# Row writes and value copies moved from VectorE to ScalarE in a projection stage, up-projection moved by one step in product keys

## The edit

In product keys the gate product of a pair (`leave`) is taken in the next pair's step, after that step's search for the largest (`best`), and the up-projection (`up`) ahead of the next pair's summing of the products; the addition to the residual comes after `mark`. In the projection stage ScalarE writes the normalised rows into `rows` by a scale and a bias for each row (`rstd` and `shift` = -mean * rstd), and TensorE turns them from there; the tile `xn` and the copy `keep` are gone. ScalarE also copies the value products and the logits, without a bias. The value's bias is multiplied by Wo in the routing stage and added to the output bias, and the router's bias is added to all logits there. TensorE's loop over the blocks is written out.

```diff
@@ -785,6 +785,15 @@
                                                     weights.keys[:], start=True, stop=True)
                     last.then_inc(sc_ok, 1)
 
+                def up(n):
+                    pe.wait_ge(gw_ok, n + 2)
+                    pe.wait_ge(o_left, n + 1)
+                    for t in range(2):
+                        for e in range(DC):
+                            last = nc.tensor.matmul(pO[:, t * D:(t + 1) * D], gw[:, e, t * P:(t + 1) * P], weights.upw[:, e, :],
+                                                    start=e == 0, stop=e == DC - 1)
+                    last.then_inc(o_ok, 1)
+
                 def step(n, b, i, final):
                     if i % 2 and not final:
                         norms(b + 2 + i // 2)
@@ -792,6 +801,8 @@
                         pieces(b + 2 + i // 2, range(QCH))
                     if not (final and i >= 1):
                         scores(n + 3, b + (i + 3) // 2, (i + 3) // 2 % 2, (i + 3) % 2)
+                    if not isinstance(n, int) or n > 0:
+                        up(n - 1)
                     pe.wait_ge(gw_ok, n + 1)
                     for t in range(2):
                         pe.wait_ge(prod_ok, n * 2 + t + 1)
@@ -802,15 +813,10 @@
                         last.then_inc(summed, 1)
                     if i % 2 and not final:
                         turn_norms(b + 2 + i // 2)
-                    pe.wait_ge(gw_ok, n + 2)
-                    pe.wait_ge(o_left, n + 1)
-                    for t in range(2):
-                        for e in range(DC):
-                            last = nc.tensor.matmul(pO[:, t * D:(t + 1) * D], gw[:, e, t * P:(t + 1) * P], weights.upw[:, e, :],
-                                                    start=e == 0, stop=e == DC - 1)
-                    last.then_inc(o_ok, 1)
                     if i % 2 == 0 and not final:
                         pieces(b + 2 + i // 2, range(QCH, PIECES))
+                    if final and i == 3:
+                        up(n)
 
                 for b in range(2):
                     pieces(b, range(QCH))
...
@@ -822,7 +828,7 @@
                     else:
                         scores(2, 1, 1, 0)
                     pieces(b, range(QCH, PIECES))
-                rounds(pe, step)
+                rounds(pe, step, first=1)
 
             @block.scalar
             def _(act):
...
@@ -1016,22 +1022,26 @@
 
                 def step(n, b, i, final):
                     after = not (final and i == 3)
+                    started = not isinstance(n, int) or n > 0
                     if after:
                         pair = Search(n + 1, (i + 1) % 2)
                         pair.best()
-                    if not (final and i >= 2):
-                        if i % 2 == 0:
-                            inverse(b + 1 + i // 2, (1 + i // 2) % 2)
-                    if not isinstance(n, int) or n > 0:
-                        onto_res(n - 1)
+                    if started:
+                        x = (i - 1) % 4
+                        leave(n - 1, b + (i - 1) // 2, x // 2, x % 2)
+                    if not (final and i >= 2) and i % 2 == 0:
+                        inverse(b + 1 + i // 2, (1 + i // 2) % 2)
                     if after:
                         pair.only_four()
                         pair.mark()
+                    if started:
+                        onto_res(n - 1)
+                    if after:
                         pair.mask()
                         pair.sums()
                         pair.shares()
-                    leave(n, b + i // 2, i // 2, i % 2)
                     if final and i == 3:
+                        leave(n, b + i // 2, i // 2, i % 2)
                         onto_res(n)
 
                 inverse(0, 0)
...
@@ -1146,18 +1153,22 @@
                 act.nop().then_inc(store_free, 1)
                 act.nop().then_inc(v_ok, 1)
 
+                act.nop().then_inc(v_left, 2)
+
                 def root(n):
-                    act.wait_ge(var_ok, n * 2 + 1)
+                    act.wait_ge(var_ok, n * 3 + 1)
                     nc.scalar.activation(std[:], std[:], ACT.Sqrt).then_inc(std_ok, 1)
 
-                def keep(n):
-
-                    act.wait_ge(xn_ok, n * SUB + SUB)
-                    act.nop().then_inc(relay, 1)
-                    nc.scalar.activation(rows[:, bass.ds(n * SUB, SUB), 0:D], xn[:], ACT.Copy).then_inc(kept, 1)
+                def normalise(n):
+
+                    act.wait_ge(var_ok, n * 3 + 3)
+                    for s in range(SUB):
+                        tile = bass.ds(n * SUB + s, 1)
+                        nc.scalar.activation(rows[:, tile, 0:D].rearrange("p a n -> p (a n)"), res[:, tile, :].rearrange("p a n -> p (a n)"),
+                                             ACT.Identity, scale=rstd[:, s:s + 1], bias=shift[:, s:s + 1]).then_inc(xn_ok, 1)
 
                 def turn(n, h):
-                    act.wait_ge(turned, n + 2)
+                    act.wait_ge(turned, n + 1)
                     if not isinstance(n, int) or n > 1:
                         act.wait_ge(v_ok, (n - 1) * SUB + 1)
                     nc.scalar.activation(xT[:, h], pT[:], ACT.Copy).then_inc(x_ok, 1)
@@ -1169,24 +1180,36 @@
                 def second_part(j, h, qk):
                     act.wait_ge(rest1, j * 2 + qk + 3)
                     nc.scalar.activation(parts[:, h, qk, 1], rest[:, qk], ACT.Copy).then_inc(part1, 1)
+
+                def heads(j, h, qk):
+                    for s in range(qk * 2, qk * 2 + 2):
+                        act.wait_ge(v_ok, j * SUB + s + 2)
+                        act.nop().then_inc(relay, 1)
+                        nc.scalar.activation(vp[:, h, :, s, :, 0:HD], pV[:, s % 2, 0:D].rearrange("p (g h c) -> p g h c", g=HG, c=HD),
+                                             ACT.Copy)
+                        lg = logits[:, bass.ds(j * SUB + s, 1), :].rearrange("p a e -> p (a e)")
+                        nc.scalar.activation(lg, pV[:, s % 2, D:D + EXPERTS], ACT.Copy).then_inc(v_left, 1)
 
                 def two_blocks(jj, final):
                     for h in range(2):
                         j = jj * 2 + h
                         more = not (final and h)
                         if more:
-                            keep(j + 1)
+                            normalise(j + 1)
                             turn(j + 1, 1 - h)
                         act.wait_ge(store_free, j + 1)
                         first_part(j, h, 0)
+                        heads(j, h, 0)
                         second_part(j, h, 0)
                         if not final:
                             root(j + 2)
                         first_part(j, h, 1)
+                        heads(j, h, 1)
                         second_part(j, h, 1)
 
+                act.wait_ge(padded, 2)
                 root(0)
-                keep(0)
+                normalise(0)
                 turn(0, 0)
                 root(1)
                 with act.Fori(0, BLOCKS // 2 - 1) as jj:
...
@@ -1202,7 +1225,7 @@
                     pe.wait_ge(x_ok, n + 1)
                     for d in range(DC):
                         for s in range(SUB):
-                            last = nc.tensor.transpose(pT[:, d, s * P:(s + 1) * P], xn[:, s, d * P:(d + 1) * P], ident[:])
+                            last = nc.tensor.transpose(pT[:, d, s * P:(s + 1) * P], rows[:, n * SUB + s, d * P:(d + 1) * P], ident[:])
                     last.then_inc(turned, 1)
 
                 def two_blocks(jj, final):
...
@@ -1219,7 +1242,7 @@
                             if qk == 0 and not (final and h):
                                 transposes(j + 1)
                             for s in range(qk * 2, qk * 2 + 2):
-                                pe.wait_ge(v_left, (j * SUB + s) * 2 + 1)
+                                pe.wait_ge(v_left, j * SUB + s + 1)
                                 for d in range(DC):
                                     last = nc.tensor.matmul(pV[:, s % 2, 0:D + EXPERTS], xT[:, h, d, s * P:(s + 1) * P], wv[:, d, :],
                                                             start=d == 0, stop=d == DC - 1)
@@ -1227,23 +1250,19 @@
 
                 transposes(0)
                 pe.wait_ge(w_ok, W_ALL)
-                with pe.Fori(0, BLOCKS // 2 - 1) as jj:
-                    two_blocks(jj, False)
-                two_blocks(BLOCKS // 2 - 1, True)
+                for jj in range(BLOCKS // 2):
+                    two_blocks(jj, jj == BLOCKS // 2 - 1)
 
             @block.vector
             def _(dve):
 
-                dve.nop().then_inc(turned, 1)
-                dve.nop().then_inc(kept, 1)
                 dve.nop().then_inc(r_ok, 1)
                 dve.nop().then_inc(rest1, 2)
                 dve.nop().then_inc(p_left, 2)
-                dve.nop().then_inc(v_left, 3)
 
                 def variance(n):
                     if not isinstance(n, int) or n > 0:
```

(71 more changed lines are left out.)

2 lines of the change are left out of this document (removed).

## The computation

```python
xn = _layernorm(x)
x = x + _L0_attn_ref(xn, ...) + _L0_ffn_ref(xn, ...)       # state-space block; product keys
xn = _layernorm(x)                                         # the second LayerNorm
x = x + _L1_attn_ref(xn, ...) + _L1_ffn_ref(xn, ...)       # attention; mixture of 8 experts, top 1

def _L0_ffn_ref(hidden_states, Wq, bq, bn_gamma, bn_beta, sub_key0, sub_key1, expert_down, expert_up):  # 8 heads of 64
    ...                                                    # q: projected, normalised over all tokens
    ts0, ti0 = jax.lax.top_k(s0, 4); ts1, ti1 = jax.lax.top_k(s1, 4)
    ...                                                    # 16 combinations of each head
    w = jax.nn.softmax(top_s, axis=-1)
    eh = jax.nn.gelu(jnp.einsum('bshkd,bsd->bshk', expert_down[idx], hidden_states), approximate=False)
    return jnp.einsum('bshko,bshk->bso', expert_up[idx], eh * w)

def _L1_attn_ref(x, Wq, bq, Wk, bk, Wv, bv, Wo, bo):       # 16 heads of 16
    Q = x @ Wq + bq
    K = x @ Wk + bk
    V = x @ Wv + bv
    Q, K = _rope_pair(Q, K)
    ...                                                    # causal softmax attention gives ctx
    return ctx @ Wo + bo

def _L1_ffn_ref(h, gate_w, gate_b, w1, b1, w2, b2):
    logits = x @ gate_w.T + gate_b
    probs = jax.nn.softmax(logits, axis=-1)
    idx = jnp.argmax(probs, axis=-1)
    top_prob = jnp.max(probs, axis=-1)
    ...                                                    # placement by capacity, two matmuls, gather
```

## Baseline

| what | value |
|---|---|
| median of three runs | 2130.75 us (2128.35 to 2131.59) |
| profiled execution, own time | 2131.2 us |
| span of its profile | 2129.4 us |
| busy over the span: PE, DVE, ACT, POOL | 1814.8, 1440.5, 931.2, 575.5 us |
| product keys, 430 to 670 us: busy of 240.0 us | PE 185.3, DVE 214.8, ACT 80.6, POOL 213.4 |
| projection stage, 720 to 735 us: busy of 15.0 us | PE 11.8, DVE 14.1, ACT 5.6, POOL 8.0 |
| end of product keys, of the projection stage | 678.6 us, about 826 us |
| routing's last VectorE instruction; first matmul of attention, released by the load of `op_v` | 848.3 us; 855.7 us |

### Profiler output for the unedited kernel

One profiled execution on the slowest core, in us unless ns is written; L12 is line 12 of the kernel. 1 busy time (PEld: TensorE's weight loads), 2 busy tenths in 40 slices (PEclk: granted clock), 3 DMA queues, 4 the chain that ended last, 5 costly groups with the idle time before them and its releaser, 6 DMA issues. The chain is left out here.

```text
span 2129.4 us, 32992 instructions
## 1 busy us (share of the span) xinstructions
PE 1814.8 (85%) x10302; PEld 920.4 (43%) x10302; DVE 1440.5 (68%) x4017; ACT 931.2 (44%) x1188; POOL 575.5 (27%) x453
## 2 busy tenths in 40 slices
PE   4999998888865783488999999899999998899997
PEld 3444555455554441122322222223222225677776
DVE  7458885599894896488888888788888852212111
ACT  4014432634320343145766676567666673131221
POOL 4000000399885456600101010111011012222221
PEclk7899999899987996578999999899999999999999
DMA  4200000000001447420303030212112006232320
GB/s 149 100 0 0 0 0 0 1 1 0 1 1 56 138 134 161 111 51 1 67 5 55 18 61 12 39 35 45 28 33 39 1 2 223 84 127 82 122 75 14
DMA packets 67036, 110.37 MB, mean 52 GB/s; under 512 B 15384, under 2 KB 50462, under 8 KB 64080
## 3 DMA queue, kind: packets, MB, share of 16 engines
q1 hardware_dynamic: 61520, 97.35, 17.1%
q0 software_dynamic: 5376, 11.27, 1.6%
HBM read 71.71 MB, written 40.18 MB: 53 GB/s over the span
## 5 line engine op out<-in xcount | busy, mean ns | idle before, releaser
L1890 DVE TENSOR_REDUCE at_peak<-at_pM 128x1 f32<-128x512 f32 (+3 forms) x1152 | 705.2, 657 | 151.4 <-PE at_pM L1757 86.0
L1849 ACT ACTIVATE at_prob<-at_pS 128x1024 f32<-128x1024 f32 (+3 forms) x640 | 541.9, 895 | 291.9 <-PE at_pS L1790 290.1
L1790 PE MATMUL at_pS<-op_q,op_k 128*128 128x512 bf16 (+7 forms) x1280 | 322.5, 369 | 4.3 <-ACT at_prob L1849 1.8
L1805 PE MATMUL at_pO<-at_prob,op_v 128*17 128x512 f32 (+3 forms) x2560 | 299.6, 540 | 24.3 <-POOL at_prob L1716 23.7
L1757 PE MATMUL at_pM<-op_k,op_q 64*128 64x512 bf16 (+3 forms) x1280 | 236.2, 374 | 81.8 <-DVE at_peak L1890 49.5
L1716 POOL TENSOR_SCALAR_AFFINE_SELECT at_prob<-at_prob 128x512 f32<-128x512 f32 x128 | 81.5, 637 | 779.7 <-ACT at_prob L1849 779.5
L1757 PEld LDWEIGHTS at_pM<-op_k,op_q 64*128 64x128 bf16 x1280 | 65.1, 94 | 407.9 <-DVE at_peak L1890 341.5
L1790 PEld LDWEIGHTS at_pS<-op_q,op_k 97*128 97x128 bf16 (+1 forms) x1280 | 95.4, 100 | 143.0 <-ACT at_prob L1849 58.0
L2098 PE MATMUL me_pH<-me_xT,ex_w 128*128 128x320 f32 x512 | 141.3, 437 | 0.6 <-DVE me_xT L2147 0.6
L2108 PE MATMUL me_pO<-ex_w,me_h 128*128 128x256 f32 x640 | 139.7, 379 | 0.6 <-ACT me_h L2129 0.6
L2108 PEld LDWEIGHTS me_pO<-ex_w,me_h 128*128 128x128 f32 x640 | 120.9, 190 | 17.3 <-ACT me_h L2129 1.1
(11 more groups left out here) (234 smaller groups left out, 2556.3 us busy)
## 6 DMA issues: line engine op xcount, KB each, us to landing
ex_w<-in_w SPq DMA_DIRECT2D x16, 1024.0 KB, 8.2
split_rows<-pj_parts SPq DMA_DIRECT2D x32, 384.0 KB, 3.3
op_q<-split_rows SPq DMA_DIRECT2D x96, 128.0 KB, 3.7
op_k<-split_rows SPq DMA_DIRECT2D x96, 128.0 KB, 4.1
moe_in<-ss_empty SPq DMA_DIRECT2D x20, 258.0 KB, 4.3
ex_xe<-moe_in SPq DMA_DIRECT2D x8, 645.0 KB, 4.4
v_padded<-pj_vp SPq DMA_DIRECT2D x32, 136.0 KB, 3.0
op_v<-v_padded SPq DMA_DIRECT2D x8, 544.0 KB, 3.7
```

The lines of the kernel that those rows point to most:

```text
L1790: last = nc.tensor.matmul(pS[:, pair, odd, r * P:], k[0:ROWS_OF[odd], s, odd, pair, kt * P:(kt + 1) * P], q[0:ROWS_OF[odd], s, odd, pair, ...
L1805: last = nc.tensor.matmul(pO[32 * h:32 * h + VCOLS, r * P:], v[:, s, kt, h * VCOLS:(h + 1) * VCOLS], prob[:, step % RING, h, r * P:], star ...
L1849: nc.scalar.activation(prob[:, step % RING, pair * 2:pair * 2 + 2, r * P:], pS[:, pair, :, r * P:], ACT.Exp, scale=HD ** -0.5).then_inc(p_ ...
L1890: nc.vector.tensor_reduce(peak[:, pairs[0]:pairs[-1] + 1, odd, qs, ch], pM[:, bank, 0:len(pairs) * width].rearrange("p (r k) -> p r k", r= ...
```

## Timing with the edit

Run time went up by 2.3%.

The changed kernel is slower: 2177.28 us (median of four runs, 2176.41 to 2179.53) against 2129.55 us (also four runs, one more than in the table of the kernel before), a ratio of 1.0226 with a 95% interval of 1.0208 to 1.0244, so 47.7 us more. The prediction had 2138 us.

What follows compares the result with a forecast made beforehand. The prediction took a projection block's period as a 16.4 us loop through several engines, with waits in product keys. Its terms, +13 - 1 + 0.5 - 5 = +7.5 us on 2130.75, gave 2138 us, range 2125 to 2147.

Steps and rivals of the forecast that it cites:

- every second pair should wait about 1 us before its residual: Product keys: the up-projection, now behind query pieces and scores on TensorE, makes every second pair wait about 1 us.
- -5 us: Product keys: net term taken for the stage, from some 10 us of regained waits and new waits before the residual.
- The hoped-for gain: Product keys: of VectorE's 17.3 us waits for the summed product in twelve pairs, some 10 us could go over all sixteen.
- +13 us for its blocks: Projection stage: row writes behind ScalarE's second part start transposes 2.2 us later, in six blocks: +13 us.
- -1 us for its start: Start of the projection stage: two loads fewer give back 1 us.
- the estimate was 2.0: Projection stage: a ScalarE write of 256 scaled columns should take about 0.5 us, four 2.0 us.
- 2.2 had been forecast: Projection stage: transposes start near 730.8 instead of 728.4 us, 2.2 us more with the reciprocal's gap taken off.
- The load more in routing: Routing: one load more costs 0.5 us.
- The forecast's way to a faster kernel: Row writes of 0.35 us starting earlier (+3 us), product keys regaining 10 us: 2123 us; faster by over 0.2% had chance 0.19.

## Review

### Why the prediction was right on the projection stage and wrong on product keys

**The main cause, which the forecast missed.** TensorE takes its work in the order of the program, and the change put the up-projection of a pair behind the next query pieces and scores. VectorE has to add its result to the residual in the middle of the next search, before the weights that GpSimd waits for. With the changed product keys alone the kernel took 29.5 us more; with the up-projection moved to the head of TensorE's step, ahead of the pieces and scores, and nothing else, 0.6 us more, which is within the measurement. That queue place explains the loss of product keys. The other part of the 47.7 us is the projection stage, whose part of the change cost 15.6 us alone.

**The step that failed** was "every second pair should wait about 1 us before its residual", with its "-5 us" for the stage, which measured 29.5 us more. The order was seen and the wait mis-sized: VectorE waited 56.2 us in eight pairs, 7.0 us each. (10 us regained less 1 us in each of eight pairs would have left -2 us, not -5.) The profile of before held the sizes: after a gate product TensorE took 8.05 us for the query pieces (510.59 to 518.64), 1.95 us for the scores and 1.99 us for an up-projection, 12.0 us together, while VectorE has about 6 us of other work between the gate product and the residual (521.7 to 528.0 in the kernel after): a wait of some 6 us, by this estimate, and not of 1. In one such pair of the changed kernel it came to 15.8 us from the gate product to the residual (521.7 to 537.5) and a wait of 9.5, for two more reasons.

First, the Gelu of the gates waits for the gate product, since it writes over the gates that the product reads, and the query pieces wait for the Gelu to free their banks in PSUM. ScalarE waited 57.0 us for the gate product before and 97.4 us after, and TensorE then waited 23.7 us for the Gelu, a wait that is not among those of before. The gate product, taken some 3 us later, does not do this alone: with the up-projection first and the gate product as late, TensorE did not wait for the Gelu at all, and the time was that of before. With the up-projection left behind and the gate product put back ahead of the search, 6.9 of the 29.5 us came back. Second, the clock: in that pair the query pieces, begun 2.1 us after the gate product, took 9.95 us, for after the 4.0 us wait TensorE was granted 0.50 of its full speed from 523.87 to 529.5 us, and 0.99 behind that; the pieces of before ran at 1.00.

**The hoped-for gain.** The forecast held that some 10 us of VectorE's waits for the summed product could go, by taking the gate product later. In the changed kernel they fell from 22.2 to 11.3 us, beside 56.2 us of new waits. But with the up-projection first, where the loss is gone, they were 20.0 us, 10.2 of them in one pair as before: 2.2 us of the hoped-for 10 went. And nothing came of it: the time was that of before (ratio 0.9983 to 1.0007), while TensorE's waits for the gate product rose from 14.1 to 26.5 us and GpSimd's for the sums from 5.8 to 20.6, as its waits for the weights fell from 18.1 to 5.4.

**Right in mechanism and nearly in size: the projection stage.** The forecast had +13 us for its blocks and -1 us for its start, because ScalarE writes the normalised rows only behind the second bf16 part of the rotated keys, for which it waits for GpSimd. Alone this part of the change cost 15.6 us. The four row writes took 2.06 us (the estimate was 2.0), and the transposes started 6.5 us after VectorE had handed over the rotated keys, in place of 4.4: 2.1 us more, where 2.2 had been forecast. The value and logits copies held up nothing there, since ScalarE still waited 1.55 us for GpSimd behind them. What was missing is the clock: the way from the transposes to the end of the key projection took 8.4 us on average over the six blocks, in place of 7.7 (9.0 and 8.0 us in one block of each), and the transposes took 1.97 us in each of them, where before they had taken 1.1 to 2.0. Together these 2.8 us make a block of 19.0 us on average where it had been 16.2. When only the order on ScalarE was changed, rows ahead of the second part, the kernel took 2122.96 us, 23.1 us less than with this part of the change as it was, so it is the order and not the amount of ScalarE's work that cost the time. The Trainium skill, Perfetto Trace Analysis, section "Optimizing Scalar/DVE Operations", says that with VectorE saturated it may make sense to move some of its work to ScalarE. VectorE was busy for 70.1 of 75 us, and the trace agrees in one order only: the same move made the kernel 15.6 us slower with the row writes behind the second part and 7.5 us faster with them ahead of it.

**Small terms.** The two loads fewer at the start of the projection stage had been put at -1 us: from its first load to its first projection matmul it took 10.4 us before and 9.7 after. The load more in routing had been put at 0.5 us: ScalarE's first operation in attention did come 22.2 us after routing's first load, in place of 21.7, but the first matmul, which waits for a load of values in both kernels, came 27.7 us after it in place of 28.7, so the traces show no cost there. The forecast's way to a faster kernel, row writes of 0.35 us and all of product keys' waits regained, occurred in neither half.

On the order of TensorE's work, the Trainium skill, TensorE: Matmul & The Clock Gate, section "The mechanism", says that matmuls start and end strictly in the order of the program. The trace agrees: the up-projection, ready at 521.7 us, began at 535.45, when the scores had been issued.

### What to carry to other kernels

Before an operation is put later in an engine's queue, list who waits for it, and through which buffers: here 12 us of pieces and scores came to stand ahead of a 1.9 us up-projection that VectorE needed, and through VectorE GpSimd. A later operation elsewhere that was harmless alone (the gate product, which through the Gelu frees the banks of the next pieces) lengthened that wait. Work moved to an idle engine should go where that engine waits for another; the same move cost 15.6 us with the row writes behind such a wait and gained 7.5 us with them within it. A combination of the two orders that did best, up-projection first and rows ahead of the second part, was not tried.

### What the runs showed of the hardware

A longer idle time of TensorE made the next matmuls dearer as well. Stretches of a projection block, with the busy time of each engine and then the granted clock, for the kernel after:

```profile
763.05:765.00 1.95, 1.95 (x9) 1.95 (x10) 0.80 (x6) 0.00 (x0) 0.92 (x1) 0.50 0.00 0
764.80:768.50 3.70, 3.70 (x11) 2.88 (x10) 0.00 (x0) 2.31 (x4) 1.31 (x1) 0.50 0.97 309
```

And for the run with the rows ahead of the second part:

```profile
727.64:728.70 1.06, 1.06 (x9) 1.06 (x10) 0.91 (x2) 0.89 (x1) 0.09 (x1) 0.99 0.00 0
728.60:732.10 3.50, 3.50 (x11) 2.68 (x10) 2.46 (x10) 2.31 (x4) 3.49 (x2) 0.51 0.00 0
```

After 5.3 us of idle time the eight transposes ran at 0.50 of full speed (the level of 1.2 GHz) and took 1.97 us; after 2.7 us they ran at 0.99 (2.4 GHz) and took 1.09. The value product behind them was at half speed in both, 3.7 and 3.6 us, against 1.94 us for the same eight matmuls at full speed later in the block. So 0.9 us of the transposes' time in the changed kernel is the clock and not the work. The kernel before had both: its transposes took 1.10 us after 3.1 us of idle time (from 744.73 us) and 1.97 after 4.4 (from 760.67). Over product keys too the granted clock fell from 0.91 to 0.83 with the new waits; alone it does not explain the loss, as it was 0.86 in the kernel with the up-projection first, which took the time of before.

A ScalarE write of 256 columns took 0.38 us as a plain copy from PSUM, and 0.59 us with a scale and a bias for each row from SBUF, alone; four of the latter in a row took 2.06 us.
